# Cosine running sums moved from PSUM to SBUF, and their PSUM bank given to turned tokens, angles and denominators

### Which function is being tuned?

```python
def _layer_norm(x, w, b):
    mu = jnp.mean(x, axis=-1, keepdims=True)
    var = jnp.mean(jnp.square(x - mu), axis=-1, keepdims=True)
    return (x - mu) * jax.lax.rsqrt(var + LN_EPS) * w + b

def _cos_attention(y, W_Q, W_K, W_V, W_O):          # 16 heads of 64
    q = jnp.einsum('btd,idh->btih', y, W_Q)
    k = jnp.einsum('btd,idh->btih', y, W_K)
    V = jnp.einsum('btd,idh->btih', y, W_V)
    q = jnp.tanh(q) * (PI / 4)
    k = jnp.tanh(k) * (PI / 4)
    cos_k, sin_k = (jnp.cos(k), jnp.sin(k))
    cos_KV = jnp.cumsum(cos_k * V, axis=1)
    sin_KV = jnp.cumsum(sin_k * V, axis=1)
    cos_Q, sin_Q = (jnp.cos(q), jnp.sin(q))
    heads = cos_Q * cos_KV + sin_Q * sin_KV
    cos_K = jnp.cumsum(cos_k, axis=1)
    sin_K = jnp.cumsum(sin_k, axis=1)
    denom = cos_Q * cos_K + sin_Q * sin_K + COS_EPS
    heads = heads / denom
    return jnp.einsum('dhi,btih->btd', W_O, heads)

y = _layer_norm(x, ln1_w, ln1_b)
x = x + _cos_attention(y, W_Q, W_K, W_V, W_O)
y = _layer_norm(x, ln2_w, ln2_b)
mlp = jnp.dot(jax.nn.gelu(jnp.dot(y, W1) + b1), W2) + b2      # 256 -> 1024 -> 256
return x + mlp
```

### Which lines change?

The cosine running sums (`j` = 0) are written to, scanned in and read from a tile in SBUF, `sums`. The bank that they had is now `turn_ps`, and turned tokens, angles and denominators go there; `h_ps` holds hidden activations alone. The waits for the gelu around the small products go away, other waits are set beside the product that they guard, and TensorE's and ScalarE's orders change: the first angle product comes ahead of the hidden chunk, the second behind it and ahead of the products that bring down and weigh; the first turn of the feed-forward tokens comes right after the hidden chunk. No instruction's shape changes.

```diff
--- before.py
+++ after.py
@@ -1378,7 +1378,8 @@
         hidden_parts = sb("hidden_parts", [P, 2, 2, S], F32R)
 
 
-        v_ps, run_ps, h_ps = [ps("v0_ps"), ps("v1_ps")], ps("run_ps"), ps("h_ps")
+        sums = sb("sums", [P, S])
+        v_ps, turn_ps, h_ps = [ps("v0_ps"), ps("v1_ps")], ps("turn_ps"), ps("h_ps")
         wo_ps = [ps("wo0_ps"), ps("wo1_ps")]
         out_ps = [ps("out0_ps"), ps("out1_ps")]
 
@@ -1681,18 +1682,18 @@
                                                  op0=ALU.add, op1=ALU.add).then_inc(added.sem, added.tick())
 
             def weigh_keys(n, j):
-                k, out = n % 2, run_ps if j == 0 else v_ps[n % 2]
+                k, out = n % 2, sums if j == 0 else v_ps[n % 2]
                 dve.tensor_tensor(out[:, :], v_ps[k][:, :], keys[k][:, j, :],
                                   ALU.mult).then_inc(weighted_ready.sem, weighted_ready.tick())
 
             def sum_up(n, j):
-                row = run_ps if j == 0 else v_ps[n % 2]
+                row = sums if j == 0 else v_ps[n % 2]
                 dve.wait_ge(weighted_ready.sem, weighted_ready.at(2 * n + j + 1))
                 dve.tensor_tensor_scan(row[:, :], ones[:, :].broadcast_to([P, S]), row[:, :], 0.0, ALU.mult,
                                        ALU.add).then_inc(scanned.sem, scanned.tick())
 
             def weigh_queries(n, j):
-                k, row = n % 2, run_ps if j == 0 else v_ps[n % 2]
+                k, row = n % 2, sums if j == 0 else v_ps[n % 2]
                 if j == 0:
                     dve.wait_ge(queries_landed[n % QUERIES].sem, queries_landed[n % QUERIES].at(32 * (n // QUERIES + 1)))
                 dve.wait_ge(scanned.sem, scanned.at(2 * n + j + 1))
@@ -1799,21 +1800,22 @@
 
             def front(s, m, at):
                 if at in ("turn0", "turn1"):
-                    channels(s, int(at[4]), h_ps, trF, yF_full, yF_hi, front_T[m], scale1, shift1)
-                if at == "angles":
-                    for q in range(2):
-                        act.wait_ge(angles.sem, angles.at(q + 1, s))
-                        act.activation(trig[:, q, :], h_ps[0:ROWS, :], ACT.Tanh).then_inc(tanhs.sem, tanhs.tick())
+                    channels(s, int(at[4]), turn_ps, trF, yF_full, yF_hi, front_T[m], scale1, shift1)
+                if at in ("angle0", "angle1"):
+                    q = int(at[5])
+                    act.wait_ge(angles.sem, angles.at(q + 1, s))
+                    act.activation(trig[:, q, :], turn_ps[0:ROWS, :], ACT.Tanh).then_inc(tanhs.sem, tanhs.tick())
+                if at == "trig":
                     act.wait_ge(tanhs.sem, tanhs.at(2, s))
                     act.activation(trig[:, :, :], trig[:, :, :], ACT.Sin, scale=float(np.pi / 4),
                                    bias=phase[0:ROWS, :]).then_inc(trig_ready.sem, trig_ready.tick())
                 if at == "denominator":
                     act.wait_ge(den_done.sem, den_done.at(1, s))
-                    act.activation(den[:, :], h_ps[0:ROWS, :], ACT.Identity, bias=floor[0:ROWS, :]).then_inc(den_taken.sem,
+                    act.activation(den[:, :], turn_ps[0:ROWS, :], ACT.Identity, bias=floor[0:ROWS, :]).then_inc(den_taken.sem,
                             den_taken.tick())
 
             def back_channel(s, c):
-                channels(s, c, h_ps, trB, yB_full, yB_hi, back_T, scale2, shift2)
+                channels(s, c, turn_ps, trB, yB_full, yB_hi, back_T, scale2, shift2)
 
             def hidden_chunk(u):
                 act.wait_ge(up_done.sem, up_done.at(u + 1))
@@ -1832,7 +1834,9 @@
             front(0, 0, "turn0")
             front(0, 0, "turn1")
             high_weights(1)
-            front(0, 0, "angles")
+            front(0, 0, "angle0")
+            front(0, 0, "angle1")
+            front(0, 0, "trig")
             norm_front(1)
             front(0, 0, "denominator")
             high_weights(2)
@@ -1847,12 +1851,15 @@
                         act.wait_ge(wo_done.sem, wo_done.at(done - 1))
                     act.activation(head_parts[:, done % 2, 0, :], heads[done % 2][:, :], ACT.Copy).then_inc(heads_hi.sem,
                             heads_hi.tick())
+                if c == 2 and live(s + 1):
+                    front(s + 1, (s + 1) % 2, "angle0")
                 if 0 <= u < CHUNKS:
                     hidden_chunk(u)
                 if c == 0 and live(s + 1):
                     front(s + 1, (s + 1) % 2, "turn1")
                 if c == 2 and live(s + 1):
-                    front(s + 1, (s + 1) % 2, "angles")
+                    front(s + 1, (s + 1) % 2, "angle1")
+                    front(s + 1, (s + 1) % 2, "trig")
                 if c == 2 and live(s - 1):
                     norm_back(s - 1)
                 if c == 3 and live(s - 1):
@@ -1890,7 +1897,7 @@
 
             def turn_tokens(src, c):
                 for n in range(TB):
-                    last = pe.transpose(h_ps[:, n * P:(n + 1) * P], src[:, n, c * P:(c + 1) * P], g.ident[:, :])
+                    last = pe.transpose(turn_ps[:, n * P:(n + 1) * P], src[:, n, c * P:(c + 1) * P], g.ident[:, :])
                 return last
 
             def value(n):
@@ -1920,13 +1927,13 @@
                     pe.wait_ge(split.sem, split.at(1))
                 if q:
                     pe.wait_ge(tanhs.sem, tanhs.at(2 * s + 1))
-                product(h_ps[0:ROWS, :], [([w[:, k, q, :] for w in wqk],
+                product(turn_ps[0:ROWS, :], [([w[:, k, q, :] for w in wqk],
                                            [y[:, k, :] for y in front_T[s % 2]]) for k in range(KC)]).then_inc(angles.sem,
                         angles.tick())
 
             def denominator(s):
                 pe.wait_ge(front_step.sem, front_step.at(2, s))
-                pe.matmul(h_ps[0:ROWS, :], both[:, :], run[:, :], start=True, stop=True).then_inc(den_done.sem,
+                pe.matmul(turn_ps[0:ROWS, :], both[:, :], run[:, :], start=True, stop=True).then_inc(den_done.sem,
                         den_done.tick())
 
             def up(u):
@@ -1971,15 +1978,6 @@
                 if n + 1 < CHUNKS:
                     value(n + 1)
 
-                if c == 0 and live(s + 1):
-                    pe.wait_ge(yF_full.sem, yF_full.at(1, s + 1))
-                if c in (1, 2) and live(s + 1):
-                    pe.wait_ge(yF_full.sem, yF_full.at(2, s + 1))
-                if c in (3, 4, 5) and live(s + 1):
-                    pe.wait_ge(tanhs.sem, tanhs.at(2, s + 1))
-                if c == 6 and live(s + 1):
-                    pe.wait_ge(den_taken.sem, den_taken.at(1, s + 1))
-
                 def bring_down():
                     if 0 <= u - 1 < CHUNKS:
                         down(u - 1)
@@ -1988,45 +1986,40 @@
                     if 0 <= n - 2 < CHUNKS:
                         weigh(n - 2)
 
-                def hidden_read():
-                    if 0 <= u < CHUNKS:
-                        pe.wait_ge(hid_ready.sem, hid_ready.at(u + 1))
-
-
-                if c == 1:
+                if c in (1, 4):
+                    if c == 4:
+                        bring_down()
                     weigh_heads()
-                if c == 4:
-                    bring_down()
-                    weigh_heads()
+                if c == 2 and live(s + 1):
+                    find_angles(s + 1, 0)
                 if 0 <= u < CHUNKS:
                     up(u)
-                if c not in (4, 5):
-                    bring_down()
+                if c == 3 and live(s - 1):
+                    if live(s + 1):
+                        pe.wait_ge(tanhs.sem, tanhs.at(2, s + 1))
+                    elif live(s):
+                        pe.wait_ge(den_taken.sem, den_taken.at(1, s))
+                    turn_back(s - 1, 0)
                 if c == 5:
                     weigh_heads()
                 if c == 0 and live(s + 1):
-                    hidden_read()
+                    pe.wait_ge(yF_full.sem, yF_full.at(1, s + 1))
                     turn_front(s + 1, 1)
                 if c == 2 and live(s + 1):
-                    hidden_read()
-                    find_angles(s + 1, 0)
-                if c == 3 and live(s - 1):
-                    hidden_read()
-                    turn_back(s - 1, 0)
+                    find_angles(s + 1, 1)
                 if c == 5 and live(s + 1):
-                    hidden_read()
+
+                    pe.wait_ge(tanhs.sem, tanhs.at(2, s + 1))
                     denominator(s + 1)
                 if c == 7 and live(s + 2):
-                    hidden_read()
+                    pe.wait_ge(den_taken.sem, den_taken.at(1, s + 1))
                     turn_front(s + 2, 0)
-                if c == 5:
+                if c != 4:
                     bring_down()
+                if c == 3 and live(s - 1):
+                    turn_back(s - 1, 1)
                 if c not in (1, 4, 5):
                     weigh_heads()
-                if c == 2 and live(s + 1):
```

(3 more changed lines are left out.)

### What did one profiled run look like?

One profiled execution on the slowest core, in us unless ns is written; L12 is line 12 of the kernel. 1 busy time (PEld: TensorE's weight loads), 2 busy tenths in 40 slices (PEclk: granted clock), 3 DMA queues, 4 the chain that ended last, 5 costly groups with the idle time before them and its releaser, 6 DMA issues. The chain is left out here.

```text
span 2939.2 us, 54578 instructions
## 1 busy us (share of the span) xinstructions
PE 2483.4 (84%) x20412; PEld 2258.0 (77%) x20412; DVE 1803.0 (61%) x3235; ACT 1351.1 (46%) x2053; POOL 812.7 (28%) x1194
## 2 busy tenths in 40 slices
PE   4888888994269999954677778869999999999999
PEld 3666667773169999952466667759999999999999
DVE  7555555545358888857877777826645544555444
ACT  1454445441047776743344334334445545445454
POOL 6444455503600000024556665640000000000000
PEclk8899999977589999986798888989999999999999
DMA  9993000000267777765545554514322222222222
GB/s 302 329 331 101 1 2 1 1 1 30 88 188 227 243 238 231 226 196 124 138 124 138 138 133 129 145 49 144 127 91 85 83 93 87 89 87 89 87 80 87
DMA packets 194351, 373.36 MB, mean 127 GB/s; under 512 B 28708, under 2 KB 104680, under 8 KB 193128
## 3 DMA queue, kind: packets, MB, share of 16 engines
q1 hardware_dynamic: 184792, 343.31, 38.3%
q0 software_dynamic: 9360, 27.27, 2.8%
HBM read 336.95 MB, written 100.66 MB: 149 GB/s over the span
## 5 line engine op out<-in xcount | busy, mean ns | idle before, releaser
L2305 DVE TENSOR_TENSOR e_h_lo<-e_h,e_h_hi 128x512 fp32r<-128x512 f32 x320 | 221.7, 693 | 300.5 <-ACT e_h_hi L2381 300.5
L2443 PE MATMUL e_h_ps<-e_yT_hi,e_w_hi 128*128 128x256 f32 x1280 | 362.4, 283 | 3.0 <-ACT e_h L2367 2.2
L2459 PE MATMUL e_y_ps<-e_w_hi,e_h_hi 128*128 128x256 f32 x1280 | 358.8, 280 | 2.4 <-DVE e_h_lo L2305 2.2
L2443 PE MATMUL e_h_ps<-e_yT_lo,e_w_hi 128*128 128x256 f32 x1280 | 358.3, 280 | 0.0
L2443 PE MATMUL e_h_ps<-e_yT_hi,e_w_lo 128*128 128x256 f32 x1280 | 358.2, 280 | 0.0
L2459 PE MATMUL e_y_ps<-e_w_hi,e_h_lo 128*128 128x256 f32 x1280 | 355.4, 278 | 0.0
L2459 PE MATMUL e_y_ps<-e_w_lo,e_h_hi 128*128 128x256 f32 x1280 | 355.2, 278 | 0.0
L2381 ACT ACTIVATE e_h_hi<-e_h 128x512 fp32r<-128x512 f32 x320 | 202.2, 632 | 277.1 <-DVE e_h L2300 220.8
L2367 ACT ACTIVATE e_h<-e_h_ps,e_b 128x512 f32<-128x512 f32 x320 | 219.2, 685 | 174.4 <-PE e_h_ps L2443 152.3
L2300 DVE TENSOR_TENSOR e_h<-e_h,e_spread 128x512 f32<-128x512 f32 x256 | 176.8, 691 | 133.6 <-ACT e_h L2367 132.5
L468 DVE TENSOR_REDUCE a_top<-a_ring 128x2 f32<-128x1024 f32 (+3 forms) x256 | 202.7, 819 | 84.4 <-PE a_ring L676 83.4
(11 more groups left out here) (363 smaller groups left out, 6999.6 us busy)
## 6 DMA issues: line engine op xcount, KB each, us to landing
e_w<-in_w SPq DMA_DIRECT2D x78, 1024.0 KB, 5.7
e_spread<-share_store SPq DMA_DIRECT2D x512, 128.0 KB, 2.9
a_keys<-rows_store SPq DMA_DIRECT2D x128, 256.0 KB, 4.8
a_queries<-rows_store SPq DMA_DIRECT2D x86, 256.0 KB
a_running_hidden<-rows_store SPq DMA_DIRECT2D x42, 256.0 KB
e_xs<-sorted_x SPq DMA_DIRECT2D x39, 256.0 KB, 5.4
sorted_y<-e_ys POOLq DMA_DIRECT2D x39, 256.0 KB, 5.7
e_stage_buf<-in_w_all SPq DMA_DIRECT2D x10, 512.0 KB, 3.7
```

The source lines that it names most:

```text
L2305: dve.tensor_tensor(h_parts[q % 2][1][:, :], h[:, q % 2, :], h_parts[q % 2][0][:, :], ALU.subtract).then_inc(h_lo.sem, h_lo.tick())
L2443: last = pe.matmul(h_ps[q % 2][:, cols], l, r, start=(m == 0), stop=(m == len(ops) - 1))
L2459: last = pe.matmul(y_ps[n][:, 0:D], h_parts[q % 2][a][:, n * P:(n + 1) * P], w2[b][:, c, :], start=(q == 0 and m == 0), stop=(q == CH - 1 ...
```

### How fast was the old version?

| quantity | value |
|---|---|
| time, median of 3 runs (lowest to highest) | 2934.99 us (2928.84 to 2935.5) |
| the profiled execution's own time | 2940.87 us |
| its span in the profile | 2939.2 us |
| mean granted TensorE clock | 0.923 |
| TensorE busy | 2483.4 us (84%) |
| VectorE busy | 1803.0 us (61%) |
| ScalarE busy | 1351.1 us (46%) |
| GpSimd busy | 812.7 us (28%) |
| second attention, first instruction to the next part's first load | 1301.3 to 1971.8 us |
| busy in 1500 to 1600 us: TensorE, VectorE, ScalarE, GpSimd | 77.8, 78.5, 36.7, 61.6 us |
| granted clock in 1500 to 1600 us | 0.88 |
| start of the denominators' reciprocal, by batch | 1555.2, 1631.1, 1708.6, 1781.2, 1849.4 us |

### What was predicted before the run?

The prediction took VectorE as the longest chain in the batch at 1600 us, binding about five of eight groups. About 30 us gained less some 20 us of cost left 10 us faster: 2925 us, range 2893 to 2960.

### What happened to the run time?

Change in run time: +0.64%.

The changed kernel takes 2953.4 us (median of 7 runs) against 2934.99 us before: a ratio of 1.0064, interval 1.0047 to 1.008, slower by 0.64%. The prediction had 2925 us, faster.

A forecast was written before the change was run, and what follows sets the result against it.

The forecast's parts named there:

- The new operands collide, at about 0.5 us a group, 32 us.: Second attention: cosine scan and its product with the queries, reading SBUF twice, collide with GpSimd; 0.5 us for 64 groups, 32 us.
- five of eight groups are bound by it, so 20 us reach the end: Second attention: about five of eight groups are bound by VectorE, so some 20 us of the 32 us cost reach the end.
- The strongest way to the other side: Second attention: scan holds the port 1.2 us, head sums wait, VectorE loses 1 us a group; about 2965 us; slower 0.29.
- the first two idle times of VectorE: Batch at 1600 us: 5.50 us for the next channels' values, 4.78 us for turned feed-forward tokens; 4 us off both together.
- shorter step: Second attention: a shorter TensorE stage, about 1 us of gelu wait gone, counted within the 4 us off VectorE's idle times.
- The denominator's 1.37 us wait goes: Second attention: the denominator's product no longer follows the gelu, so ScalarE's 1.37 us wait goes, in about four batches.
- In sum 30 us gained: Second attention: 5.4 us a batch in about four batches, less where the last wait is short, in all about 30 us.

### Why was the prediction wrong?

Predicted was a gain of 10 us: 30 us gained by TensorE's new order, 20 us of cost from cosine sums in SBUF that reach the end. Measured was a loss of 18.4 us (2953.4 against 2934.99 us, ratio 1.0064, 1.0047 to 1.008).

**The main cause.** The cosine scan over the tokens now has two operands in SBUF (the sums, and the broadcast column of ones), and GpSimd's sum of the heads, which reads SBUF, can no longer run beside it. In the changed kernel 23 of the 64 head sums started in the first 1.1 us of such a scan and took 2058 to 2220 ns each; before, 36 did, and none took more than 1316 ns. The head sum takes 1679 ns on average instead of 1289, and then lies across VectorE's next SBUF-only product, which takes 1000 to 1035 ns instead of 678. Moving the sums alone, with the old order, made the kernel 45 us slower (2979.92 us, ratio 1.0161). The new order alone, with the sums in PSUM, made it 16 us faster (2918.88 us, 0.9942). The Trainium skill says this on its page "SBUF — State Buffer", section "Who interferes with whom": a VectorE instruction with two SBUF inputs contends with a GpSimd instruction that reads SBUF, and the one that starts second waits for the whole of the first. The trace agrees to within 0.22 us: a head sum that started 0.15 us into a scan of 1.21 us took 2.13 us instead of 1.29, and the product behind it, started under the head sum, ended 0.55 us after it.

**Step by step.**

- *The new operands collide, at about 0.5 us a group, 32 us.* Right as a price on VectorE: the scan and the products lost 27.7 us over the 64 groups of value channels (scan 84.2 against 77.8 us, products 64.7 against 43.4 us), 0.43 us each. Against the kernel with the new order and the sums in PSUM, VectorE was busy 28.7 us longer in the whole stage (519.8 against 491.2 us).
- *Only VectorE's slower instructions count, and five of eight groups are bound by it, so 20 us reach the end.* This is the step that failed. With the new order, putting the sums in SBUF cost 34.5 us, 0.54 us for every group. No row of the trace before gives the share of five in eight, and the runs do not bear it out: in the profiled executions the stage grew by 32.0 us where VectorE's busy time grew by 28.7. VectorE's own wait for the head sum, which the sum put at nothing, came on top: it grew from 2.2 us with the sums in PSUM to 13.4 us, because the delayed head sum (107.5 against 82.5 us before) must have read the weighted products before VectorE writes the next ones. A pair of runs on the new order shows which operand does it. With the scan alone on two SBUF operands the head sums took 20.4 us longer, VectorE was busy 12.5 us longer and waited 7.8 us more for head sums, and the time rose by 20.8 us. With the product alone the head sums took 2.0 us longer, VectorE was busy 0.8 us longer and waited 1.8 us more, and the time did not rise (2918.92 against 2918.88 us). ScalarE rounds the heads ahead of the tanh, the gelu and the turned tokens, and its waits for head sums are 245.9 us with the sums in PSUM and 291.8 us in SBUF. How much of the delay comes back to VectorE that way, and how much by its own wait, no run separates.
- *The strongest way to the other side: the scan keeps every head sum waiting, 1 us a group, about 2965 us.* The sum gives 2969 (2935 + 64 - 30), not 2965. This mechanism is what happened, with 0.87 us a hit (2156 ns on average instead of 1289) but in 23 of 64 groups: 34.5 us, not 64, on a gain smaller than the 30 us assumed. In the trace before, the scan and the head sum already start 0.15 us apart where GpSimd is free, released by the same product, and 36 of the 64 overlap in this way, so a collision in many groups was to be expected.
- *The early second angle product shortens the first two idle times of VectorE by 4 us a batch.* Right in kind, a little less in size. The idle time ahead of the turned tokens' low parts fell from 46.8 to 15.7 us over the stage with the order alone (11.7 in the changed kernel), but the wait for the next values grew from 29.7 to 39.4 us: together 21.4 us less, about 3 us in each of seven batches. Not all of it is this product's: with it alone at its old place (sums in PSUM) the two idle times are 34.7 and 27.0 us, together 61.7 instead of 55.1. The kernel was then 10.6 us slower (with the sums in PSUM) and 12.8 us slower (in SBUF). TensorE gained no shorter step: in the changed kernel the wait for the gelu gave way to one for the first tanh (21.4 us; 14.1 with the order alone).
- *The denominator's 1.37 us wait goes, a gain in four or more batches.* ScalarE's waits for that product fell from 10.8 to 3.9 us in all, but VectorE's idle time ahead of the reciprocals is 28.3 us before, 27.2 with the order alone and 29.1 in the changed kernel. What it waits for, ScalarE's copy, comes behind the rounding of a head sum in ScalarE's order, and that head sum stands behind GpSimd's gathers: in the batch at 1600 us the head sum started at 1625.84, the denominators' copy at 1630.38 us before. No run tested this gain by itself.
- *In sum 30 us gained.* Measured 16 us with the sums in PSUM, so this term was mis-sized by 14 us and the cost by 14.5, which together make the 28 us between forecast and result. With the sums in SBUF the order is worth more, 26.5 us (2979.92 - 2953.4), so the two parts of the change don't add: 45 - 16 would be 29 us, and the whole lost 18.4.

### What carries over to other kernels?

Before an operand moves from PSUM to SBUF, count the SBUF inputs of every VectorE instruction that reads it, a broadcast column of constants included, and look at what GpSimd runs at that moment: two such instructions released by the same semaphore collide whenever GpSimd is free to start, here in 23 of 64 groups. Price the delay on both engines and the waits that it causes, and not only the instruction that was changed. Two edits each made one VectorE instruction 8 us slower in all: the one that also held up GpSimd's head sums, by 20 us, cost 21 us of time, the other nothing, though GpSimd has the lowest busy share on the page. Of a change with two parts, time each alone; here the order was worth 16 us, and the bank that it needed was paid for with 34.5.

### What did the runs show of the hardware?

- A scan over 128x512 fp32 runs at the same speed from PSUM and SBUF when undisturbed (medians 1217 and 1213 ns), but one that reads SBUF twice collides with GpSimd: 23 of 23 head sums that started in its first 1.1 us took 2058 ns or more. With the scan's values in PSUM and its ones in SBUF it kept 1205 ns on average beside the same GpSimd work, even when it wrote SBUF, and the 23 head sums that started in its first 1.1 us took 1300 ns at most: two SBUF inputs matter, not the SBUF output.
- The column of ones is a single element per partition, repeated; it seems to count as an SBUF input all the same. VectorE's product of the values (PSUM) with the keys (SBUF), which writes the sums to SBUF, has one SBUF input and took 661 to 693 ns in all 64 groups. No run had the scan's values in SBUF and its ones elsewhere.
- The wait goes both ways. This scan of the changed kernel started under a GpSimd subtraction that ran to 1885.82 us, and took 1.98 us; the next GpSimd subtraction, started under the scan, took 2.22 us:

```profile
1884.52 1.30 POOL L1543 TENSOR_TENSOR a_head_parts<-a_values_heads,a_head_parts 128x512 fp32r<-128x512 f32 x1 [0.74 <-ACT a_head_parts L1852]
1884.92 1.98 DVE L1692 TENSOR_TENSOR_SCAN a_sums<-a_ones,a_sums 128x512 f32<-128x512 f32 x1
1885.77 2.22 POOL L1547 TENSOR_TENSOR a_hidden_parts<-a_running_hidden,a_hidden_parts 128x512 fp32r<-128x512 f32 x1
```
